# Summing the pad columns of the attention's edges on GpSimd ahead of their product with the values

**Profile.** The page is one execution under the profiler, slowest core; times in us unless marked ns, Lnnn a source line. Parts: engine busy times, 40 slices in busy tenths (PEclk is TensorE's granted clock), DMA queues, the critical chain, the costliest instruction groups (busy, mean ns, idle before and its releaser), DMA issues.

```text
span 193.8 us, 4131 instructions
## 1 busy us (share of the span) xinstructions
PE 179.0 (92%) x1494; PEld 156.7 (81%) x1494; DVE 117.5 (61%) x307; ACT 87.0 (45%) x230; POOL 70.0 (36%) x126
## 2 busy tenths in 40 slices
PE   7999999994997799996998999999999989999892
PEld 7966996792985598776875997888999989889892
DVE  6819675999878288888654574730011265678632
ACT  3495645442575378764886102554200134062210
POOL 1722349999276356479506120650000000000000
PEclk9999999999589699996999999999999999999999
DMA  6781337996989968950043200000011261000015
GB/s 162 214 199 24 102 93 212 216 209 159 207 192 219 222 185 205 205 149 2 15 144 86 81 0 3 0 0 0 0 44 41 78 149 20 2 0 0 3 28 134
DMA packets 9741, 19.41 MB, mean 100 GB/s; under 512 B 2301, under 2 KB 6415, under 8 KB 9722
## 3 DMA queue, kind: packets, MB, share of 16 engines
q0 software_dynamic: 3936, 11.45, 24.7%
q1 hardware_dynamic: 5050, 7.24, 15.2%
q10 hardware_dynamic: 736, 0.46, 0.9%
HBM read 6.75 MB, written 1.57 MB: 43 GB/s over the span
## 4 chain that ended last, share of the span: by engine, by line
PE 49%; DVE 4%; issue 1%; ACT 1%; ACTq 0%
PE bank L1601 9%; PE bank L1618 8%; PE bank L1636 4%; PE bank L1435 3%; PE bank L1551 3%; PE bank L1628 3%; PE bank L1687 2%; PE bank L1674 2%; PE bank L1449 2%; PE bank L1698 2%; PE bank L1578 1%; PE bank L1657 1%; PE bank L1715 1%; PE bank L1714 1%; PE bank L1655 1%; DVE negmax L1173 1%
## 5 line engine op out<-in xcount | busy, mean ns | idle before, releaser
L1155 DVE TENSOR_REDUCE negmax<-bank 98x2 f32<-98x392 f32 (+1 forms) x72 | 35.3, 526 | 8.0 <-PE bank L1407 7.2
L1435 PE MATMUL bank<-qop,kop 128*98 128x196 f32 (+4 forms) x140 | 24.6, 282 | 2.3 <-DMA qop<-maxt 2.3
L908 ACT ACTIVATE arena<-bank 98x392 f32<-98x392 f32 x48 | 21.5, 491 | 5.4 <-PE bank L1435 4.6
L1435 PEld LDWEIGHTS bank<-qop,kop 128*98 128x98 f32 (+4 forms) x140 | 21.3, 198 | 2.8 <-DMA qop<-maxt 2.4
L1407 PE MATMUL bank<-kop,qop 126*98 126x196 f32 x80 | 17.4, 309 | 1.3 <-DVE negmax L1155 1.1
L1601 PE MATMUL bank<-h2t,wf 96*128 96x512 f32 x72 | 17.4, 399 | 0.4 <-ACT h2t L937 0.4
L1601 PEld LDWEIGHTS bank<-h2t,wf 96*128 96x128 f32 x72 | 13.3, 188 | 3.9 <-issue 0.6
L1618 PE MATMUL bank<-wf,arena 128*128 128x192 f32 x96 | 15.8, 326 | 0.0
L1618 PEld LDWEIGHTS bank<-wf,arena 128*128 128x128 f32 x96 | 15.7, 190 | 0.1
L1240 DVE TENSOR_TENSOR arena<-bank,arena 128x384 f32<-128x384 f32 x4 | 2.2, 558 | 22.2 <-PE bank L1618 22.2
L1367 PE MATMUL bank<-arena,wqkv 96*96 96x392 f32 (+1 forms) x48 | 15.2, 456 | 0.0
(11 more groups left out here) (179 smaller groups left out, 390.0 us busy)
## 6 DMA issues: line engine op xcount, KB each, us to landing
kop<-arena POOLq DMA_DIRECT2D x20, 173.0 KB, 4.6
qop<-arena POOLq DMA_DIRECT2D x10, 227.5 KB, 5.9
qop<-arena SPq DMA_DIRECT2D x10, 130.0 KB, 4.6
qop<-arena POOLq DMA_DIRECT2D x10, 130.0 KB, 4.7
arena<-in_relw SPq DMA_DIRECT2D x2, 441.0 KB, 5.3
xt<-in_x_tok SPq DMA_DIRECT2D x4, 192.0 KB, 3.4
scratch<-arena SPq DMA_DIRECT2D x4, 192.0 KB, 2.0
k_last<-arena POOLq DMA_DIRECT2D x4, 173.0 KB, 3.5
```

The costliest lines, as they stand in the source:

```text
L908: nc.scalar.activation(pg[:, e], src[0:HWIN, 0:2 * WIN], ACT.Exp, scale=HD ** -0.5).then_inc(emptied(key), 1)
L1155: nc.vector.tensor_reduce(negmax[0:rows, n % 2, at:at + cols], ps(key)[0:rows, 0:cols * width].rearrange("p (t k) -> p t k", t=cols), AX.X ...
L1435: ins = mm(ps(key)[0:rows, at:at + n], ko(h)[:, c0:c0 + rows], rhs, start=True, stop=True)
```

**Old kernel.**

| | before |
|---|---|
| time, median of 2 runs | 196.02 us |
| time of the profiled execution | 195.92 us |
| its span in the profile | 193.8 us |
| mean granted TensorE clock | 0.965 |
| busy: TensorE matmul, VectorE, ScalarE, GpSimd | 179.0, 117.5, 87.0, 70.0 us |

**Task.**

```python
h = _layernorm(x, ln1_g, ln1_b)
h = jnp.pad(h, ((0, 0), (0, pad_h), (0, pad_w), (0, 0)))   # 16x16 -> 28x28
xw = h.reshape(B, nwh, WS, nww, WS, C).transpose(0, 1, 3, 2, 4, 5).reshape(-1, WS * WS, C)
qkv = xw @ qkv_w + qkv_b
...
scores = jnp.einsum('bqd,bkd->bqk', q, k) * SCALE + bias   # 12 heads of 16, relative positions
attn = jax.nn.softmax(scores, axis=-1)
o = jnp.einsum('bqk,bkd->bqd', attn, v)
o = o @ proj_w + proj_b
...
x1 = shortcut + o
m = jax.nn.gelu(_layernorm(x1, ln2_g, ln2_b) @ fc1_w + fc1_b, approximate=False)
out = x1 + m @ fc2_w + fc2_b        # then the spectral mixing
```

**Modification.** GpSimd adds, for each head and each of its two edges, the second pad piece to the first (24 additions of 84 or 96 rows by 128 columns), and `values_w` multiplies two pieces of each edge in place of three. It waits for GpSimd's count in place of ScalarE's reads. The additions of heads 0 to 5 stand ahead of the key loads of heads 6 to 11 in GpSimd's program; those of head 6 behind the issue of fc1's second load, those of head 7 behind the two multiplications of fc1's weights, those of heads 8 to 10 between the additions of the projection's bias to the tokens, and those of head 11 behind them.

```diff
+            def sum_pads(m):
+                for e, t, rows in ((4, edges(m)[0], 84), (5, edges(m)[1], 96)):
+                    pool.wait_ge(*is_read(("E", m, e)))
+                    if e == 5:
+                        pool.wait_ge(pads_summed, 2 * m + 1)
+                    nc.gpsimd.tensor_tensor(t[0:rows, 128:256], t[0:rows, 128:256], t[0:rows, 256:384],
+                                            ALU.add).then_inc(pads_summed, 1)
+
             def load_k(h):
                 f, j = h // HH, h % HH
+                if h >= NOK:
+                    if h > NOK:
+                        pool.wait_ge(pads_summed, 2 * (h - NOK))
+                    sum_pads(h - NOK)
                 if h == OWN:
                     pool.wait_ge(*is_full(("rel", 1, 1, 1)))
                 if h >= NOK:
...
             pool.wait_ge(wf1_in, 32)
+            pool.wait_ge(pads_summed, 2 * (NH - NOK))
+            sum_pads(6)
+            pool.wait_ge(pads_summed, 14)
             for c in range(2):
                 nc.gpsimd.tensor_tensor(wf1[:, 0, c], wf1_raw[:, c], ln2[:, c, 0:1].to_broadcast([CF, MLP]),
                                         ALU.mult).then_inc(wf1_high, 1)
 
+            pool.wait_ge(wf1_high, 2)
             for t in range(NT):
+                if t % 2 == 0 and 7 + t // 2 < NH:
+                    if t:
+                        pool.wait_ge(xpb_done, t)
+                    sum_pads(7 + t // 2)
+                    pool.wait_ge(pads_summed, 2 * (8 + t // 2))
                 nc.gpsimd.tensor_tensor(xt[:, t], xt[:, t], pb[:], ALU.add).then_inc(xpb_done, 1)
+            pool.wait_ge(xpb_done, NT)
+            sum_pads(NH - 1)
+            pool.wait_ge(pads_summed, 2 * NH)
...
             def values_w(i):
                 key = ("pvw", i)
                 pe.wait_ge(*is_free(key))
-                pe.wait_ge(*is_read(("E", 2 * i + 1, 4)))
-                pe.wait_ge(*is_read(("E", 2 * i + 1, 5)))
-                for c in range(3):
+                pe.wait_ge(pads_summed, 4 * (i + 1))
+                for c in range(2):
                     for e in range(2):
                         below, right = edges(2 * i + e)
                         for g, (src, own, pad) in enumerate(((below, 112, 84), (right, 128, 96))):
                             rows, tile = (own, 8 + g) if c == 0 else (pad, 10)
                             q0 = 32 * (2 * e + g)
                             ins = mm(ps(key)[q0:q0 + 32, 0:128], vaug[0:rows, tile, 2 * i + e],
-                                     src[0:rows, 128 * c:128 * c + 128], start=c == 0, stop=c == 2)
+                                     src[0:rows, 128 * c:128 * c + 128], start=c == 0, stop=c == 1)
```

More of the change, by code:

```diff
@@ L442, in build @@
         wf1_again = sem("wf1_again")
+        pads_summed = sem("pads_summed")
         wf1_split = sem("wf1_split")
```

**Estimate beforehand.** TensorE was taken to set the attention's pace; a transpose 2.0 us later, less 0.46 us from the two products behind the wait, made 1.5 us more: 197.5 us predicted, range 195.6 to 199.2 us.

**Effect.** Change in run time: +1.6%.

| | before | after |
|---|---|---|
| time, median | 196.29 us (10 runs, 194.43 to 198.41) | 199.63 us (11 runs, 198.09 to 201.33) |
| ratio after to before | | 1.0161, 95% interval 1.0116 to 1.0206 |
| time of the profiled execution | 195.92 us | 197.46 us |
| its span | 193.8 us | 195.6 us |
| mean granted TensorE clock | 0.965 | 0.956 |

By the ratio the kernel is 1.6% slower, 3.2 us. A ratio compares only executions free of a slower state that either kernel falls into now and then, so it need not be the quotient of the two medians. TensorE has 48 instructions fewer, and GpSimd 24 more and 12 us more work.

What follows compares the result with a forecast made beforehand.

Steps and rivals of the forecast that it cites:

- The place and length of the wait: Fourth edges' product: head 7 summed at 89.1 us, 89.4 with semaphores and later load; TensorE waits 3.9 us from 85.54 us.
- 0.86 us had been put: TensorE behind the fourth product: the 16 matmuls of the grid's values take 0.86 us before the transpose.
- 0.9 us had been put: GpSimd: 0.45 us estimated for an addition of 128 columns, so 0.9 us for a head.
- What the shorter products give: Edges' values on TensorE: a third of each 0.68 us product goes, 0.23 us each time.
- the 1.4 us bound of six products: Edges' values on TensorE: 1.4 us saved in six products, if nothing else holds TensorE.
- the forecast 1.5 us: Whole kernel: net loss of 1.5 us, the transpose 2.0 us later less 0.46 us from two later products.
- 2.0 - 0.46 = 1.5 us more: Transpose at 90.7 us, 2.0 us later; the two products behind the wait give back 0.46 us.
- the range's upper end of 199.2 us: Whole kernel: slowest time of the predicted range, 195.6 to 199.2 us around 197.5 us.
- The two ways out that the prediction named: Alternatives to 197.5 us: additions delaying key loads and casts, 201.5 us; VectorE's cast let in early, 195.5 us.
- Additions in the loop over heads that push key loads and VectorE's casts: Heads 7 to 11: loads up to 0.9 us later each, up to 4 us more, 201.5 us; slower by over 2%: 0.09.
- VectorE's cast let in ahead of the multiplications: Cast before fc1's multiplications on GpSimd: should it shorten TensorE's wait, 195.5 us; no separate chance given.

**Why the prediction had the cause right and the size too small.**

**The main cause.** The change makes the kernel slower because GpSimd adds head 7's pads behind two multiplications of fc1's weights (2.92 us), and TensorE, in order, stands 3.85 us at the edges' fourth product for them. With one move, head 7's additions ahead of the multiplications, the ratio to the kernel before was 0.9956 (0.9915 to 0.9997) where the change has 1.0161: about 4.0 us of 196 by the order of two additions, each ratio taken against the kernel before in its own set of runs. With only heads 0 to 5 summed the ratio was 0.9948, with only heads 6 to 11 1.0113. The wait costs in two ways: by its length, and by TensorE's clock behind it, which filling the wait with products of zeros gave back (1.6 us).

**The place and length of the wait: right.** The prediction had head 7 summed at 89.1 to 89.4 us and a wait of 3.9 us; it was 89.00 us and 3.85 us. It had the wait of 1.61 us that stood there already (TensorE behind VectorE's cast) inside the new one, so that the transpose behind comes 2.0 us later; it came 2.25 us later, since the grid's values held TensorE for 1.36 us where 0.86 us had been put. Two additions took 1.04 to 1.07 us with the semaphore between them, 0.9 us had been put.

**What the shorter products give: half of it right.** A product holds TensorE from its start to the next for 0.44 us (89.14 to 89.58) where it was 0.68 us. But the kernel with the shorter products and no additions took 0.9999 of the time before (0.9953 to 1.0046), so the 1.4 us bound of six products was not found. The sum counted only the two products behind the wait, 0.46 us. The fifth gave 0.21 us: it held TensorE for 0.47 us (97.63 to 98.10) where it was 0.68 us (95.66 to 96.34). The sixth gave nothing: TensorE went on 0.90 us after its start (103.80 to 104.70), of which it waited 0.25 us for ScalarE, and before the change it went on after 0.89 us (102.06 to 102.95). That the last product nevertheless came only 1.74 us later, and not 2.0 us, is the clock: from the transpose to the next values of the grid TensorE took 3.40 us (90.94 to 94.34) and before 3.68 us (88.69 to 92.37). So the profile's 1.74 us lies near the forecast 1.5 us in part by luck.

**The step that failed: the sum "2.0 - 0.46 = 1.5 us more", which put TensorE's clock behind a longer idle time at nothing, and with it the range's upper end of 199.2 us.** The measured loss is 3.2 us by the ratio (medians 199.63 us against 196.29). Every term was taken at the durations of one profiled execution. The granted clock was 0.68 from 90 to 95 us after the change, and in a second profile of the same kernel 0.71 from 85 to 90 and 0.60 from 90 to 95 us. Such a mean mixes the two levels, 1.2 and 2.4 GHz: the grid's values took 0.85 us in one stretch and 1.43 to 1.56 us in the other. The Trainium skill ("TensorE: Matmul & The Clock Gate", section "What's actually happening") states too that the clock has one level or the other, and these rows agree. What the clock is worth was measured by itself: with 3.56 us of products of zeros in the wait, and nothing else changed, the clock stayed at 1.00 and the ratio fell from 1.0139 to 1.0055 on one chip, 1.6 us (2.35 us by the medians). The rows show the same. From the fourth product to the next values of the grid TensorE took 3.87 us with the wait filled (88.62 to 92.49), and 5.20 us (89.14 to 94.34) and 5.98 us (88.35 to 94.33) in the two profiles of the change: 1.33 and 2.11 us for the clock.

**How much of this is new.** The kernel before pays for the clock too, but not each time. In its profile the clock was 0.87 and 0.79 in this stretch, and from the transpose on it lost 1.06 us (3.68 us where the filled kernel took 2.62). So this pair of profiles differs by only 0.27 us through the clock, and the spans by 1.8 us. The mean granted clocks of all executions show what one pair can't. On the chip of the filled kernel, the kernel before had 0.973 to 0.982 in 5 of 13 executions (193.71 to 195.18 us) and 0.962 to 0.965 in the other 8 (196.15 to 197.60 us). The change never had more than 0.966 in 16 executions in two sets of runs, and the filled kernel never less than 0.974 in 10. The profile of the filled kernel, whose clock is 1.00 from 85 to 95 us, has a mean of 0.982. So, as far as the mean shows it, the change makes certain a loss that the kernel before has only in a part of its executions. At 0.98 or more the filled kernel took 196.09 us on average and the kernel before 194.41 us (8 and 3 executions): 1.7 us for the wait less what it hides and saves, near the forecast 1.5 us.

What stays open is the spread of the change. Both profiled executions (197.46 and 197.44 us) are the fastest of theirs, and with one mean clock of 0.965 to 0.966 it took 198.09 to 200.21 us in the first set of runs. That mean does not say where in the execution the clock was low (all eight profiles have a low stretch from 45 to 55 us as well), and none of the longer executions has a profile.

**The two ways out that the prediction named.** Additions in the loop over heads that push key loads and VectorE's casts, up to 4 us: no, the kernel with only these additions took 0.9948 of the time before. VectorE's cast let in ahead of the multiplications, 195.5 us: yes, it took 0.27 us where it was 2.49 us, but this gives nothing where TensorE then waits for GpSimd instead. With head 7 summed first the old wait of 1.61 us went too, and the clock stayed at 1.00 in this stretch. That kernel took 194.43 us where the one before took 195.34 us on the same chip.

**What to carry to other kernels.**

When work moves to an engine with time to spare, look at where in its program order each result stands and when its user asks for it. That GpSimd was busy for only 36% of the span said nothing here: 2.92 us of unhurried work ahead of 1 us of hurried work made the wait. An idle stretch of TensorE of some 4 us is to be priced with the clock behind it, not only by its length, and filling it with products of zeros measures that price (1.6 us here). Compare the granted clock of many executions before one pair of profiles is trusted. A change that loses by its order is not a lost change: with two of the additions moved the kernel was 0.4% faster than before, most of it by the clock.

**What the runs showed of the hardware.**

VectorE's cast of 128x16 within SBUF takes 0.17 us when GpSimd is quiet, and 2.49, 1.88 and 1.82 us when it starts under the first of GpSimd's two multiplications of 96x768, in three kernels: the one before, the one without additions, and the one with heads 0 to 5 only. It ended each time within about 0.1 us of the end of the second one (87.41 and 87.31 us before the change, 87.86 and 87.75 us with no additions), so it was shut out at the boundary between the two. But with heads 6 to 11 only, a cast that started under the first multiplication came through at this boundary, with no wait of GpSimd's there (the second began at 87.58 us), and the next VectorE instruction was held to the end of the second:

```profile
86.16 2.89 POOL L725 TENSOR_TENSOR wf<-wf_raw,ln 96x768 fp32r<-96x768 f32 x2
```

```profile
87.28 0.37 DVE L1193 CAST negmax<-negmax 128x16 fp32r<-128x16 f32 x1
87.69 1.39 DVE L1195 TENSOR_TENSOR negmax<-negmax 128x16 f32<-128x16 f32 x1
```

In the change the cast started under an addition and took 0.27 us from 84.65 us, between additions that ended at 84.88 us and multiplications that began at 84.96 us. What decides at a boundary is not shown. The Trainium skill ("SBUF — State Buffer", section "Who interferes with whom") states that VectorE's copies and casts in a two-port mode and GpSimd's instructions exclude each other for a whole instruction, whoever starts first. The rows agree that the cast is shut out, in three kernels for two instructions in a row.

The clock did not follow from the length of a wait alone. It stayed at 1.00 from 85 to 95 us around waits of 2.65 us (heads 6 to 11 only), 1.53 us (no additions) and 1.25 us (heads 0 to 5 only), and was 0.87 and 0.79 around one of 1.61 us in the kernel before. Around the change's waits of 3.85 and 4.40 us it was lowered in both profiles.
